# Side work of TensorE spread over the units of an attention and mixture-of-experts kernel

### Which function is being tuned?

```python
x: (2, 1024, 128), 16 heads of 8, all float32
q, k, v = x @ Wq.T, x @ Wk.T, x @ Wv.T                    # by head
attn = softmax(q k^T * 128 ** -0.5)
attn = attn + rel_bias[h, s - t]                          # after the softmax, from a table
out = layernorm(attn @ v) * gamma + beta
x = layernorm(x + out)
logits = x @ Wr.T                                         # 8 experts
w, idx = softmax(top_k(logits, 2))
rows sorted by expert, cut into 8 equal chunks of 512
y = gelu(chunk @ W1[e]) @ W2[e]                           # 128 -> 512 -> 128
x = layernorm(x + scatter_add(y * w))
```

### What does the change do?

The values of the second batch, two blocks of four projections in unit 0 behind chunks 1 and 3, become four blocks of two behind chunks 1, 3, 5 and 7, each copied by VectorE on its own; unit 1 waits for the last copy. The corrections, four in unit 1 and four in unit 2 behind chunks 3, 4, 6 and 7, become three, three and two in units 1, 2 and 4, behind chunks 3, 5 and 7. VectorE sums the values of each batch after reading unit 1 and unit 2, no longer ahead of unit 0's output. The second batch's base sums go from unit 6 to unit 7, its turned corrections from chunks 4 and 6 to 5 and 7; the logits of full groups are made in two halves behind chunks 5 and 6, and the ranks one chunk later. GpSimd fills the key buffer (which waits for all corrections) after the first two inverse roots, no longer before them.

```diff
--- before.py
+++ after.py
@@ -66,8 +66,8 @@
 SAFE = 36.0
 CONST_STEPS = 26
 
-CORRECTIONS = {1: [(0, 0), (0, 1), (0, 2), (0, 3)], 2: [(1, 0), (1, 1), (1, 2), (1, 3)]}
-CORRECTION_CHUNKS = [3, 4, 6, 7]
+CORRECTIONS = {1: [(0, 0), (0, 1), (0, 2)], 2: [(0, 3), (1, 0), (1, 1)], 4: [(1, 2), (1, 3)]}
+CORRECTION_CHUNKS = [3, 5, 7]
 
 SPLITS = {1: (1, 0), 2: (1, 1), 4: (0, 0), 5: (0, 1)}
 
@@ -527,13 +527,13 @@
                 nc.gpsimd.tensor_tensor(rstd[:, 0:n], var_eps[:, 0:n], expo[:, 0:n], ALU.pow).then_inc(rstd_ready, 1)
 
             for it, (_, first, nt) in enumerate(ITS):
-                if it == 0:
-                    pool.wait_ge(corr_ready, B * NG)
-                    nc.gpsimd.memset(toep[:].rearrange("p h c -> p (h c)"), ONES_PAIR).then_inc(k_filled, 1)
                 for k in range(2):
                     pool.wait_ge(var_ready, it * 2 + k + 1)
                     settle(pool)
                     inverse_roots(nt)
+                if it == 0:
+                    pool.wait_ge(corr_ready, B * NG)
+                    nc.gpsimd.memset(toep[:].rearrange("p h c -> p (h c)"), ONES_PAIR).then_inc(k_filled, 1)
                 pool.wait_ge(x1_ready, it + 1)
                 settle(pool)
                 tiles = slice(first, first + nt)
@@ -751,8 +751,8 @@
                 if c == KC - 1:
                     last.then_inc(unit_done, 1)
 
-            def turn_values(slot, i):
-                for c in range(4):
+            def turn_values(slot, i, cs=range(4)):
+                for c in cs:
                     tok = (4 * i + c) * P
                     last = nc.tensor.matmul(slot[:, c * E:(c + 1) * E], xt_sb[:, tok:tok + P],
                                             wqkv_sb[:, 2 * E:3 * E], start=True, stop=True)
@@ -770,7 +770,6 @@
                 n = b * NG + g
                 if n == 0:
                     pe.wait_ge(aux_loaded[0], 16)
-                    pe.wait_ge(v_copied, 4)
                 if n > 0:
                     pe.wait_ge(corr_copied, n)
                 for kc, cols in ((KC - 1, slice(0, 2 * P)), (KC - 2, slice(P, 2 * P))):
@@ -802,12 +801,13 @@
                     last = nc.tensor.transpose(bank[:, 0, t * P:(t + 1) * P], y_ln[:, t, :], ident[:])
                 last.then_inc(y_ln_turned, 1)
 
-            def route_logits(it):
+            def route_logits(it, tiles=None):
                 pe.wait_ge(y_ln_t_copied, it + 1)
-                for t in range(ITS[it][2]):
+                for t in range(ITS[it][2]) if tiles is None else tiles:
                     last = nc.tensor.matmul(bank[:, 0, t * NE:(t + 1) * NE], y_ln_t[:, t * P:(t + 1) * P], wr_c[:],
                                             start=True, stop=True)
-                last.then_inc(logits_ready, 1)
+                if t == ITS[it][2] - 1:
+                    last.then_inc(logits_ready, 1)
 
             def route_ranks(it):
                 pe.wait_ge(mask_ready, it + 1)
@@ -819,20 +819,21 @@
                     last = nc.tensor.matmul(o, tri[:], mask[:, t, :], start=False, stop=True)
                 last.then_inc(ranks_ready, 1)
 
+            def corrections_to(u):
+                return sum(len(done) for at, done in CORRECTIONS.items() if at <= u)
+
             def bank_is_free(u):
 
                 if u == 0:
                     pe.wait_ge(v_copied, 2)
                 elif u == 1:
-                    pe.wait_ge(v_copied, 4)
+                    pe.wait_ge(v_copied, 6)
                 else:
                     pe.wait_ge(out_read, u - 1)
                 if u - 1 in CORRECTIONS:
-                    pe.wait_ge(corr_copied, sum(len(done) for at, done in CORRECTIONS.items() if at < u))
+                    pe.wait_ge(corr_copied, corrections_to(u - 1))
                 if u == 4:
                     pe.wait_ge(bias_ready, 2)
-                if u == 7:
-                    pe.wait_ge(base_read, 2)
                 if u == 8:
                     pe.wait_ge(bias_ready, 4)
                 if u > 4 and u % ITER_UNITS == 2:
@@ -848,11 +849,11 @@
                     turn_outputs(u - 1)
                 if u > 0 and c == (5 if short else 3):
                     pe.wait_ge(out_read, u)
-                if u == 0 and c in (1, 3):
-                    if c == 3:
-                        pe.wait_ge(v_copied, 3)
-                    turn_values(bank[:, 1, :], 2 + c // 2)
-                if u in CORRECTIONS and c in CORRECTION_CHUNKS:
+                if u == 0 and c % 2 == 1:
+                    if c > 1:
+                        pe.wait_ge(v_copied, c // 2 + 2)
+                    turn_values(bank[:, 1, :], 2 + c // 4, range(c // 2 % 2 * 2, c // 2 % 2 * 2 + 2))
+                if u in CORRECTIONS and c in CORRECTION_CHUNKS[:len(CORRECTIONS[u])]:
                     correction(*CORRECTIONS[u][CORRECTION_CHUNKS.index(c)], 1 - u % 2)
                 if u == 3 and c == 3:
                     sums(0, 0)
@@ -861,19 +862,21 @@
                     if c == 7:
                         pe.wait_ge(bias_ready, 1)
                     turn_correction(0, c // 2 - 2, 0)
-                if u == 6 and c == 6:
-                    pe.wait_ge(ranks_read, 1)
-                    sums(1, 1)
-                if u == 7 and c in (4, 6):
-                    if c == 6:
+                if u == 7 and c == 3:
+                    sums(1, 0)
+                if u == 7 and c in (5, 7):
+                    pe.wait_ge(base_read, 2)
+                    if c == 7:
                         pe.wait_ge(bias_ready, 3)
                     turn_correction(1, c // 2 - 2, 0)
                 if it >= 0 and u % ITER_UNITS == 1:
                     if c == (5 if short else 3):
                         turn_y(it)
-                    if c == (7 if short else 5):
+                    if c == 7 and short:
                         route_logits(it)
-                if it >= 0 and u % ITER_UNITS == 2 and c == (5 if short else 4):
+                    if c in (5, 6) and not short:
+                        route_logits(it, range(2 * c - 10, 2 * c - 8))
+                if it >= 0 and u % ITER_UNITS == 2 and c == 5:
                     route_ranks(it)
 
             pe.wait_ge(bank_read, 1)
@@ -1122,10 +1125,15 @@
 
             copy_values(1, bank[:, 1, :])
             split(raw[0], 0, HIGH)
-            copy_values(2, bank[:, 1, :])
-            copy_values(3, bank[:, 1, :])
-            dve.wait_ge(v_copied, 4)
-            for b in range(B):
+            for i in range(4):
+                half = i % 2
+                dve.wait_ge(v_ready, 3 + i)
+                nc.vector.tensor_copy(v_slots(2 + i // 2)[:, 2 * half:2 * half + 2],
+                                      bank[:, 1, 2 * half * E:(2 * half + 2) * E].rearrange("p (c h d) -> p c h d", c=2, d=D)
+                                      ).then_inc(v_copied, 1)
+            dve.wait_ge(v_copied, 6)
+
+            def sum_values(b):
                 va = v_aug[:, b * KC:(b + 1) * KC, :].rearrange("p c (h w) -> p h w c", w=VW)
                 vs = [vsum[:, b, k].rearrange("p (h d) -> p h d", d=D) for k in range(3)]
                 own(nc.vector.tensor_reduce(vs[0], va[:, :, 0:D, 0:KC - 2], AX_X, ALU.add))
@@ -1289,6 +1297,7 @@
                 if u == 8:
                     dve.wait_ge(bias_ready, 4)
                 if u == 7:
+                    take_base(1, 0)
                     own(nc.vector.tensor_copy(bias_out[:, KC + 2:2 * KC, :], ubase[:, 1, 2:3, :].broadcast_to([P, KC - 2, E])))
                     for st in range(2):
                         add_correction(1, st, 0)
@@ -1298,10 +1307,14 @@
                     center(it)
                     if short:
                         copy_unit(u)
+                    elif u in CORRECTIONS:
+                        copy_corrections(CORRECTIONS[u][:1], 1 - u % 2)
                     first_norm(it)
                     if short:
                         take_unit(u)
                     else:
+                        if u in CORRECTIONS:
+                            copy_corrections(CORRECTIONS[u][1:], 1 - u % 2)
                         second_norm(it)
                         read_unit(u)
                 elif it >= 0 and u % ITER_UNITS == 1:
@@ -1318,11 +1331,11 @@
                         read_unit(u)
                 elif it >= 0 and u % ITER_UNITS == 2:
                     take_ranks(it)
-                    if u == 6:
-                        take_base(1, 1)
                     read_unit(u)
                 else:
                     read_unit(u)
+                if u in (1, 2):
+                    sum_values(u - 1)
                 if u in SPLITS:
 
                     op, half = SPLITS[u]
```

### Where does the old version spend its time?

One profiled execution on the slowest core, in us unless ns is written; L12 is line 12 of the kernel. 1 busy time (PEld: TensorE's weight loads), 2 busy tenths in 40 slices (PEclk: granted clock), 3 DMA queues, 4 the chain that ended last, 5 costly groups with the idle time before them and its releaser, 6 DMA issues.

```text
span 374.0 us, 6788 instructions
## 1 busy us (share of the span) xinstructions
PE 340.4 (91%) x2746; PEld 134.1 (36%) x2749; DVE 130.6 (35%) x493; ACT 272.2 (73%) x327; POOL 111.7 (30%) x146
## 2 busy tenths in 40 slices
PE   7779999999999999999999999998589999999590
PEld 4322222222232222122222353343234677786240
DVE  4855123226344213613110752443641122222042
ACT  2579999999999999999999999997122442222014
POOL 9100350301100440200260206304155076647522
PEclk9989999999999999999999999999659999999896
DMA  4767539970030013400010001000003243331253
GB/s 141 202 194 191 128 137 376 388 211 2 1 89 4 21 37 88 117 0 3 7 52 2 2 2 37 23 3 30 1 30 115 92 142 121 128 115 43 60 206 112
DMA packets 21629, 34.15 MB, mean 91 GB/s; under 512 B 2685, under 2 KB 15484, under 8 KB 21468
## 3 DMA queue, kind: packets, MB, share of 16 engines
q1 hardware_dynamic: 15980, 16.64, 15.3%
q0 software_dynamic: 5184, 16.34, 12.8%
q10 hardware_dynamic: 432, 0.72, 0.6%
HBM read 13.12 MB, written 14.27 MB: 73 GB/s over the span
## 4 chain that ended last, share of the span: by engine, by line
ACT 45%; PE 43%; DVE 6%; issue 2%; DMA 2%; POOL 1%; DVEq 0%; ACTq 0%; POOLq 0%
ACT probs L656 43%; PE bank L747 10%; PE s L950 7%; PE s L955 7%; PE s L736 6%; PE s L695 3%; PE bank L779 1%; DVE qk_max L1050 1%; PE bank L808 1%; PE bank L695 1%; DMA xt_sb<-in_x_t 1%; DVE stats L1181 1%; PE s L703 1%; PE bank L765 1%; POOL by_slot L580 1%
## 5 line engine op out<-in xcount | busy, mean ns | idle before, releaser
L656 ACT ACTIVATE probs<-s 128x1024 f32<-128x1024 f32 x256 | 236.7, 1174 | 5.6 <-PE s L736 3.8
L747 PE MATMUL bank<-probs,v_aug 128*16 128x512 f32 (+1 forms) x1280 | 135.9, 515 | 1.3 <-DVE v_aug L1074 0.8
L549 POOL DMA_INDIRECT by_rank<-pay,row_idx x32 | 31.2, 977 | 82.2 <-DVE pay L1273 74.0
L679 ACT ACTIVATE probs<-s 128x512 f32<-128x512 f32 x32 | 19.1, 597 | 45.5 <-PE s L950 45.5
L736 PE MATMUL s<-q_all,toep 64*128 64x256 bf16 (+1 forms) x384 | 46.2, 311 | 3.1 <-ACT probs L656 0.2
L736 PE MATMUL s<-q_all,k_all 64*128 64x512 bf16 x256 | 42.2, 387 | 2.8 <-ACT probs L656 1.3
L747 PEld LDWEIGHTS bank<-probs,v_aug 128*16 128x16 f32 x1280 | 24.5, 95 | 46.3 <-issue 38.8
L580 POOL DMA_INDIRECT by_slot<-xt_sb,meta_to x32 | 30.8, 963 | 23.5 <-DVE xt_sb L1383 13.6
L736 PEld LDWEIGHTS s<-q_all,toep 64*128 64x128 bf16 x384 | 13.3, 94 | 49.8 <-ACT probs L656 40.3
L955 PE MATMUL s<-w_g,probs 128*128 128x128 f32 x256 | 29.8, 275 | 0.8 <-ACT probs L679 0.8
L955 PEld LDWEIGHTS s<-w_g,probs 128*128 128x128 f32 x256 | 29.1, 192 | 1.6 <-issue 1.6
(11 more groups left out here) (193 smaller groups left out, 275.1 us busy)
## 6 DMA issues: line engine op xcount, KB each, us to landing
by_rank<-xg POOLq DMA_DIRECT2D x1, 8580.0 KB, 27.5
w_g<-in_w SPq DMA_DIRECT2D x16, 256.0 KB, 3.0
q_all<-part SPq DMA_DIRECT2D x24, 128.0 KB, 5.3
toep<-in_bias_toeplitz SPq DMA_DIRECT2D x1, 2048.0 KB, 10.1
v_aug<-by_slot SPq DMA_DIRECT2D x4, 512.0 KB, 5.4
k_all<-part SPq DMA_DIRECT2D x12, 128.0 KB, 2.5
toep<-part SPq DMA_DIRECT2D x12, 128.0 KB, 2.5
xb<-in_x_rows POOLq DMA_DIRECT2D x1, 1024.0 KB, 7.6
```

Source lines behind the costliest of these rows:

```text
L549: pool.indirect_dma_start(out=by_rank, in_=pay[k][:, t, :], in_offset=None, out_offset=bass.IndirectOffsetOnAxis(ap=row_idx[:, k, t:t + 1] ...
L656: nc.scalar.activation(probs[:, at:at + GROUP, :], GROUPS[g % BUFS], ACT.Exp, scale=SCALE).then_inc(probs_ready, 1)
L679: nc.scalar.activation(h_t[c % 2][:, f, :], SLOTS[f], ACT.Gelu).then_inc(gelu_done, 1)
L747: last = nc.tensor.matmul(bank[OW * hh:OW * hh + VW, u % 2, 0:nt * P], v_aug[:, b * KC + c, h * VW:(h + 1) * VW], probs[:, at, i * nt * P: ...
```

### What were the times without the change?

| | before |
|---|---|
| median of 3 runs | 373.83 us (373.17 to 376.01) |
| the profiled execution | 375.78 us, span 374.0 us, mean granted clock 0.959 |
| PE busy | 340.4 us (91%) |
| ACT busy | 272.2 us (73%) |
| DVE busy | 130.6 us (35%) |
| POOL busy | 111.7 us (30%) |
| chain that ended last | ACT 45%, PE 43%, DVE 6% |

### What was expected?

From 26 to 78 us TensorE and ScalarE were taken to bound the kernel in turns. Values (1.1 us) plus corrections (1.3 us) save 2.4 us: 373.8 - 2.4 = 371.4 us, range 369.6 to 373.8.

### Did it help?

Change in run time: -0.53%.

| | before | after |
|---|---|---|
| median of 14 runs | 374.73 us (373.17 to 376.07) | 372.77 us (370.63 to 374.63) |
| ratio, 95% interval | | 0.9947 (0.9927 to 0.9968) |
| profiled execution | 375.78 us, span 374.0 | 374.44 us, span 372.7 |
| busy PE, ACT, DVE | 340.4, 272.2, 130.6 us | 339.5, 271.5, 133.4 us |
| chain that ended last | ACT 45%, PE 43% | ACT 48%, PE 36% |

With 374.73 us as the base, the ratio is worth 2.0 us (1.2 to 2.7). Busy times say next to nothing here: TensorE is at 91% in both. The chain shifts by 7% of the span away from TensorE, but that is no measure of the gain: behind attention, which the change leaves alone, the chain before runs through some 14.5 us of L695's matmuls (which only keep TensorE busy), and the one after through 6.8 us of them and more of GpSimd's and the DMAs' work.

A forecast was written before the change was run, and what follows sets the result against it.

The forecast's parts named there:

- Corrections: Units 1 and 2: each loses one correction of 0.65 us, 15.56 to 14.91 us, saving 1.30 us; unit 4 has room.
- Values by halves: Unit 0, up to 32.04 us: one half each of two value blocks moves behind that point, saving about 1.09 us.
- The rest of unit 0 has room: Unit 0 after 32.04 us, where the chain goes over to ScalarE: the moved halves of values fit there.
- ScalarE's wait of 1.12 us: Unit 0: four projections of values in a row (1.09 us) hold back the next scores, so ScalarE idles 1.12 us.
- Logits, ranks and base sums: Moved later, they lie under ScalarE and save nothing.
- VectorE as the way to lose: Units 1 and 2: TensorE waits behind VectorE's value sums and last-half copy, about 4 us, giving 375.5 us; no separate chance.

### Why was the prediction right, and where its terms were not?

The main cause of the measured outcome: a unit of attention can't be shorter than ScalarE's 16 exponentials, 14.74 us, and in the kernel before three stretches of this length lasted 15.36, 15.56 and 15.52 us. In the second and third TensorE had more to do than that: eight chunks of 0.54 + 0.98 us, the turned outputs at 0.59 and four corrections at 0.65 make 15.35 us, an estimate from the chain's rows. In the first its work would have fitted (the eight chunks and two blocks of new values at 1.09 make 14.3 us), but the two blocks stood close together in its first half, and ScalarE ran out of scores behind them. The change took one correction out of each of two units and spread the values over the other, until the three lasted 14.78, 14.86 and 14.87 us, and ScalarE then ran 52 exponentials in 48.22 us without a wait. The three stretches give 1.93 us of the 2.2 us that attention became shorter; the time fell by 2.0 us (ratio 0.9947, 0.9927 to 0.9968). The prediction was 371.4 us, 2.4 us under a base of 373.8 us from three runs; the 14 runs of the kernel before have their median at 374.73 us, and 372.77 us was measured for the change. The size of the gain is near in part by luck: the values were put 0.5 us too high, and 0.27 us came from a place where nothing was expected.

- **Corrections, predicted 1.30 us: right.** One correction of 0.65 us leaves each of units 1 and 2. With the corrections moved alone, the two units took 14.90 and 14.87 us, 1.31 us less together, and the whole change gave 1.35. Three corrections at uneven chunks took 0.2 us more over both units, so it is their number that counts. Unit 4 took the moved ones under ScalarE.
- **Values by halves, predicted 1.09 us: the term of the sum that was mis-sized; it measured 0.58.** The step took what left TensorE's chain, two halves of a 1.09 us block, for the gain. The stretch held 16 exponentials, so its floor was 14.74 us, and 15.36 - 1.09 = 14.27 us lay below it. The excess over the floor, 15.36 - 14.74 = 0.62 us, was the most to be had, by numbers that the prediction itself used for units 1 and 2. The halves alone gave 0.56 us there, and two whole blocks behind chunks 3 and 7 left the stretch at 15.05 us. "The rest of unit 0 has room" was also too generous: a half takes 0.64 us in the chain and not 0.545, four of them 0.38 us more than two whole blocks, and TensorE stayed in the chain to the end of the unit. One reading was off too: the prediction put ScalarE's wait of 1.12 us down to the first block. With the same block and the full clock ahead of it (the kernel with the corrections moved alone) the wait was 0.67 us, so some 0.45 us of it go with TensorE's low clock just ahead of the block. The stretch is the same at either clock, 15.36 us with whole blocks and 14.78 with halves.
- **Logits, ranks and base sums, predicted to save nothing: wrong for the logits, by 0.27 us.** The step put them under ScalarE, but the kernel before showed TensorE in the chain from 100.92 to 110.98 us, in a unit that also turns rows and makes logits, in one block of 0.99 us. With the logits in one block again, and all else changed, ScalarE took 142.23 us over that part as before; with halves 141.96.
- **VectorE as the way to lose, priced at 4 us (371.4 + 4 is 375.4, where the prediction wrote 375.5): it did not come, but the mechanism is real.** With the sums of values put back ahead of unit 0's output, TensorE waited for VectorE, ScalarE idled 2.26 us, and the kernel was slower than before (375.93 us, ratio 1.0042, 1.0010 to 1.0074). With the halves and the later sums but the old corrections, behind chunks 3, 4, 6 and 7, the sum and the split held up a copy that the next correction needs: unit 2 took 16.08 us and not 15.52, and the gain of unit 0 was lost (ratio 1.0006). In the full change that correction stands two chunks later and does not wait: the copy ends at 62.24 us, the correction begins at 63.44. So the parts of the change don't simply add up: the halves need the moved sums, and the moved sums need room between the correction that VectorE copies late and the next one. The last is read from the rows of these two kernels; the room alone was not varied.

The Trainium skill, in "ScalarE: Activation LUTs", section "What ACT_TABLE_LOAD costs", gives an activation with immediate scale and bias as 186 ns and 0.833 ns a column, with 93 ns of overlap from one to the next. An estimate from that page for 1024 columns is 946 ns. The trace has 921 ns (23.03 us for 25), 3% less, and the measurement decides: by the page 16 exponentials would take 15.1 us, more than the 14.78 us that unit 0 took after the change. By either the floor stands above the 14.27 us that the mis-sized term implied.

### What carries over to other kernels?

Where two engines take turns as the bound, a move can gain no more than the excess of the stretch over the other engine's pace (0.62 us here), however much leaves the chain (1.09 us). Side work in a pipeline with three buffers is counted by the unit: its number and total matter (1.3 us here), its exact spacing little (0.2 us), until the piece is large enough, or near enough to a hand-over, to make an engine wait for it. Before moving small work of an idle engine, look at what stands behind it in that engine's queue: 4 us of VectorE's sums, at 36% busy, turned a gain of 2 us into a loss.

### What did the runs show of the hardware?

The 14 runs of the kernel before lie in two groups, 373.2 to 374.2 us and 375.2 to 376.1 us, whose medians lie 2.0 us apart, as much as the change is worth. The profiled executions show one source of such differences, TensorE's clock just as unit 0 starts. The windows' columns are the stretch, its length, the exponentials' busy time and number, the mean granted clock, the DMA share and GB/s. The kernel before:

```profile
22.00:26.00 4.00, 3.03 (x5) 0.57 0.82 220
```

The changed kernel with the logits in one block, the same view:

```profile
22.00:26.00 4.00, 3.80 (x5) 1.00 0.86 245
```

Its chain:

```profile
21.70 0.70 DVE v_aug L1075
...
25.01 0.64 PE bank L757 x4
...
39.79 0.58 PE bank L765 x4
```

The chain of the kernel after, which had the low clock (0.57 at 22 to 26 us):

```profile
21.73 0.70 DVE v_aug L1077
...
22.47 1.91 PE bank L747 x8
```

In the kernel before the clock was granted at 1.2 GHz for most of 22 to 26 us; eight value products took 1.91 us and not 1.05, and ScalarE waited 0.97 and 1.12 us. With the logits in one block the clock stayed at 2.4 GHz, and ScalarE waited once, 0.22 us. The kernel after and the one with the logits in one block differ only far behind this place. VectorE's copy of the values began at 21.73 and 21.70 us, the first turning at 41.26 and 39.79 us: the low clock cost 1.44 us. How busy TensorE was just before does not tell them apart: 0.78 us of the 2 us from 20 to 22 us in each of the three kernels. Another trace, of unevenly spaced corrections, also had the full clock and its first turning at 38.16 us, but 1.66 us of that lead were there at 20.07 us, where its copy began; their cause is open. The Trainium skill, in "TensorE: Matmul & The Clock Gate", section "What's actually happening", says that the monitor behind the clock runs freely and does not restart with the kernel, so that the moment of a change of clock varies from run to run. The traces agree: the kernel with only the corrections moved had its low clock (0.57) at 14 to 18 us and full clock at 22 to 26. What share of the groups in the times it explains wasn't tried.

A block of four matmuls of 128 columns, as the trace counts them, costs 0.64 us in the chain, one of eight 1.09. Two small ones cost 0.19 us more than one large. That is as long as one load of weights (190 ns on average, L757), and fits a first load that nothing hides; no run took it apart further. The Trainium skill's page "TensorE: Matmul & The Clock Gate", section "Step-by-step: what each phase is for", says that weight loads are pulled ahead of matmuls in flight. Inside a block the trace agrees: in the kernel before the eight loads behind chunk 1 and their matmuls both begin at 26.39 us and run beside each other for 0.97 and 1.16 us.
